# Output stages reworked: weights loaded and rows normalised during attention, residual and beta added there, one plain fp32 product

**Profiler page.** The page is one execution under the profiler, slowest core; times in us unless marked ns, Lnnn a source line. Parts: engine busy times, 40 slices in busy tenths (PEclk is TensorE's granted clock), DMA queues, the critical chain, the costliest instruction groups (busy, mean ns, idle before and its releaser), DMA issues. The chain is left out here.

```text
span 1424.8 us, 23894 instructions
## 1 busy us (share of the span) xinstructions
PE 1069.3 (75%) x7606; PEld 710.2 (50%) x7607; DVE 755.6 (53%) x1972; ACT 633.3 (44%) x1187; POOL 217.6 (15%) x299
## 2 busy tenths in 40 slices
PE   0005758888446399999999618599999996599998
PEld 0004613333335167676767417376777774435554
DVE  2366567775485422222222166488888886543332
ACT  2443436666101023333232135599899995222221
POOL 4002002223431122222222111000000002310000
PEclk9999959999765599999999858799999998799999
DMA  9942955200681100101011045843030002000000
GB/s 351 430 210 67 268 158 157 71 22 2 238 254 60 45 30 29 37 29 37 29 35 32 15 144 173 229 130 72 20 86 6 2 2 64 0 1 15 15 15 15
DMA packets 71415, 128.15 MB, mean 90 GB/s; under 512 B 18460, under 2 KB 58980, under 8 KB 68004
## 3 DMA queue, kind: packets, MB, share of 16 engines
q1 hardware_dynamic: 66820, 114.76, 25.4%
q0 software_dynamic: 4512, 12.33, 2.7%
HBM read 92.40 MB, written 34.47 MB: 89 GB/s over the span
## 5 line engine op out<-in xcount | busy, mean ns | idle before, releaser
L1036 DVE CUSTOM_DVE_ANT_0 attn_core_neg<-attn_core_ps_s,neg_rel 128x512 f32<-128x512 f32 x256 | 169.4, 688 | 34.6 <-PE attn_core_ps_s L938 34.5
L994 ACT ACTIVATE attn_core_prob<-attn_core_neg,attn_core_row_min 128x512 f32<-128x512 f32 x256 | 176.4, 720 | 22.4 <-DVE attn_core_row_min L1036 22.3
L947 PE MATMUL attn_core_ps_t<-ident,attn_core_prob 128*128 128x128 f32 x1024 | 162.0, 281 | 13.4 <-ACT attn_core_prob L994 13.3
L947 PEld LDWEIGHTS attn_core_ps_t<-ident,attn_core_prob 128*128 128x128 f32 x1024 | 117.7, 142 | 59.9 <-ACT attn_core_prob L994 47.9
L1622 ACT ACTIVATE experts_h_t<-experts_ps_t,b1c 128x128 f32<-128x128 f32 x312 | 84.9, 383 | 136.2 <-PE experts_ps_t L1573 136.2
L1580 PE MATMUL experts_ps_y<-w_all,experts_h_t 128*128 x624 | 142.9, 383 | 2.1 <-ACT experts_h_t L1622 2.1
L1561 PE MATMUL experts_ps_h<-w_all,experts_x_t 128*128 x312 | 142.3, 599 | 1.3 <-issue 0.7
L855 DVE CUSTOM_DVE_ANT_0 attn_core_junk<-attn_core_ps_s,neg_causal 128x384 bf16<-128x384 f32 (+3 forms) x256 | 113.6, 488 | 41.6 <-PE attn_core_ps_s L732 40.7
L1580 PEld LDWEIGHTS experts_ps_y<-w_all,experts_h_t 128*128 128x128 f32 x624 | 116.8, 192 | 17.4 <-issue 2.8
L1647 DVE COPY experts_h<-experts_ps_h 128x512 f32<-128x512 f32 x78 | 54.0, 692 | 130.1 <-PE experts_ps_h L1561 130.1
L813 ACT ACTIVATE attn_core_prob_t<-attn_core_ps_t 128x1024 f32<-128x1024 f32 (+1 forms) x96 | 83.9, 878 | 65.4 <-PE attn_core_ps_t L756 64.3
(11 more groups left out here) (255 smaller groups left out, 1793.4 us busy)
## 6 DMA issues: line engine op xcount, KB each, us to landing
embed_ring<-in_L_tok_weight SPq DMA_DIRECT2D x16, 2000.0 KB, 14.7
w_all<-in_L_ffn_w SPq DMA_DIRECT2D x16, 1024.0 KB, 12.8
qk_scratch<-attn_qk_parts SPq DMA_DIRECT2D x32, 384.0 KB, 3.4
attn_q<-qk_scratch SPq DMA_DIRECT2D x6, 1536.0 KB, 9.4
attn_k<-qk_scratch SPq DMA_DIRECT2D x6, 1536.0 KB, 15.5
qk_scratch<-attn_qk_parts SPq DMA_DIRECT2D x32, 256.0 KB, 3.5
qk_scratch<-attn_qk_parts SPq DMA_DIRECT2D x32, 128.0 KB, 3.5
combine_y<-y_rows SPq DMA_DIRECT2D x4, 1024.0 KB, 8.0
```

Of the source, the lines that this page charges most:

```text
L947: last = nc.tensor.transpose(ps_t[slot][:, kt * P:(kt + 1) * P], prob[:, slot, kt * P:(kt + 1) * P], ident[:])
L994: nc.scalar.activation(prob[:, slot, 0:width[i]], neg[:, slot, 0:width[i]], ACT.Exp, bias=row_min[:, slot:slot + 1], scale=-1.0).then_inc( ...
L1036: nc.vector.tensor_tensor_reduce(neg[:, slot, 0:width[i]], ps_s[n % 2][:, 0:width[i]], neg_bias[:, lo:lo + width[i]], 1.0, BIG, ALU.add, A ...
```

**Old kernel.**

| what | value |
|---|---|
| time, median of 3 runs | 1426.92 us (1424.5 to 1428.29) |
| the profiled execution's own time, its span | 1426.61 us, 1424.8 us |
| embedding | 0 to 109.8 us |
| first projection, core, output stage | from 109.8, 189.1, 365.4 us |
| routing, experts, combine | 425.4 to 839.8 us |
| second projection, core, output stage | from 839.8, 918.4, 1199.6 us |
| sign layers | 1237.0 us to the end |

**Task.**

```python
h = tok_ref(x, table)                                    # 4 x 512 tokens, 256 wide
h = h + attn0(layernorm(h))      # 16 heads of 16, causal; o @ Wo + bo, layer norm, gamma, beta
h = h + moe(layernorm(h))        # 8 experts, the best 2 of each token
h = h + attn1(layernorm(h))      # one Wqkv, bias by relative position; out @ Wout + bout
h = h + signs(layernorm(h))      # three layers with weights of +1 and -1
# the attention part, both times
q, k, v = heads(x @ Wq + bq), heads(x @ Wk + bk), heads(x @ Wv + bv)
o = softmax(q k^T / 4 + mask or bias) @ v
```

**Modification.** Projection weights are loaded in the stage ahead (embedding, combine). The projection stage computes keys and queries ahead of the values, holds two sequences' turned rows, splits straight from PSUM, and no longer writes a full fp32 copy. The core stage loads the output weights; GpSimd adds beta (or the bias) to the residual and divides the heads of three sequences by their sums there, with VectorE inverting the sums. The output stage divides only the last sequence, and uses one fp32 product. Cut to its core:

```diff
@@ embed_stage, combine_stage: SyncE, after its own loads
+                weights.load(sp)
@@ qkv_stage
-        norm, turn = Norm(st), Turn(st, F32R)
+        norm, turn = Norm(st), Turn(st, F32R, 2)
@@ GpSimd
-                nc.gpsimd.memset(v_rows[:, :, :, HD:], 1.0).then_inc(ones_set, 1)
+                pool.wait_ge(turn.row_ready, count(2 * TPS))
+                nc.gpsimd.memset(v_rows[:, :, :, HD:], 1.0).then_inc(ones_set, 1)
@@ TensorE
+                for b in range(SEQS):
+                    pe.wait_ge(turn.lo_ready, count(DC * b + DC))
+                    keys_and_queries(b)
+                    if b + 1 < SEQS:
+                        turn.on_tensor(nc, pe, b + 1, lambda j: xn[:, j, :], ident)
+                    values(b)
@@ ScalarE: one instruction for two
-                        nc.scalar.activation(full[:, k, :], ps_qk[m][:], ACT.Identity, bias=bias_q[:, m:m + 1],
-                                             scale=-0.25 if m < DC else 1.0).then_inc(qk_full, 1)
-                        act.wait_ge(stored[m], count(16 * STORES * b))
-                        nc.scalar.activation(qk_parts[:, m, 0, :], full[:, k, :], ACT.Copy).then_inc(qk_hi, 1)
+                    if b:
+                        act.wait_ge(stored[m], count(16 * STORES * b))
+                    nc.scalar.activation(qk_parts[:, m, 0, :], ps_qk[m][:], ACT.Identity, bias=bias_q[:, m:m + 1]
+                                         ).then_inc(qk_hi, 1)
@@ causal_attention_stage, attention_stage
                 stacks.load(sp, 1)
+                output.load(sp)
@@ GpSimd, spread over the steps
+                        output.shift(step).then_inc(shifted, 1)
+                        output.heads_over_sums(b, i).then_inc(normed, 1)
@@ VectorE, once for each group of four heads
+                def invert_sums(group):
+                    dve.wait_ge(o_copied, count(group + 1))
+                    nc.vector.reciprocal(output.inv[:, group // QUAD, :, group % QUAD * 4:group % QUAD * 4 + 4],
+                                         ps_back[:, :, :, HD]).then_inc(o_out, 1)
@@ rows_out_stage
+                for i in range(TPS):
+                    output.heads_over_sums(SEQS - 1, i).then_inc(row_ready, 1)
@@ TensorE
-                        for pw, px in PRODUCTS:
-                            for c in range(DC):
-                                x = (turn.hi, turn.lo)[px][:, c, j * P:(j + 1) * P]
-                                last = nc.tensor.matmul(ps_y[j][:], x, (w_hi, w_lo)[pw][:, c, :],
-                                                        start=n == 0, stop=n == 3 * DC - 1)
+                        for c in range(DC):
+                            last = nc.tensor.matmul(ps_y[j][:], x_t[:, b % 2, c, j * P:(j + 1) * P], wf[:, c, :],
+                                                    start=c == 0, stop=c == DC - 1)
+                turn(0)
+                for b in range(SEQS):
+                    if b + 1 < SEQS:
+                        turn(b + 1)
+                    project(b)
```

More of the change, by code:

```diff
@@ L298, with __init__ @@
 class Turn:
-    def __init__(self, st, dt):
+    def __init__(self, st, dt, buffers=1):
         self.dt = dt
         self.ps = [st.ps(f"turned{c}", [P, SEQ]) for c in range(DC)]
-        self.hi = st.sb("x_hi", [P, DC, SEQ], dt)
-        self.lo = st.sb("x_lo", [P, DC, SEQ], dt)
+        self.parts = [[st.sb(f"x_{x}{n}", [P, DC, SEQ], dt) for x in ("hi", "lo")] for n in range(buffers)]
+        self.hi, self.lo = self.parts[0]
         self.row_ready = st.sem("row_ready")
@@ L309, in __init__, with of @@
         self.lo_ready = st.sem("x_lo_ready")
+    def of(self, b):
+        return self.parts[0] if len(self.parts) == 1 else self.parts[b % len(self.parts)]
     def plain(self, x):
@@ L334, in on_vector, with __init__, load, wait @@
             dve.wait_ge(self.hi_ready, count(DC * b + c + 1))
-            nc.vector.tensor_tensor(self.lo[:, c, :], self.ps[c][:], self.plain(self.hi[:, c, :]),
+            hi, lo = self.of(b)
+            nc.vector.tensor_tensor(lo[:, c, :], self.ps[c][:], self.plain(hi[:, c, :]),
                                     ALU.subtract).then_inc(self.lo_ready, 1)
-def qkv_stage(nc, name, ident, resid, w_parts, b_qk, b_v, qk_scratch, v_rows, stacks):
+class Projection:
+    def __init__(self, nc, ctx, name, w_parts, b_qk, b_v):
+        sb = lambda n, shape: ctx.enter_context(nc.sbuf_tensor(f"{name}_{n}", shape, F32))
+        self.wf = sb("wf", [P, DC, 3 * D])
+        self.bias = sb("bias", [P, 2 * D // P])
+        self.bv = sb("bv", [P, D])
+        self.loaded = ctx.enter_context(nc.semaphore(f"{name}_loaded"))
+        self.w_parts, self.b_qk, self.b_v = w_parts, b_qk, b_v
+        self.loads = 0
+    def load(self, sp):
+        at = 0
+        for w in self.w_parts:
+            n = w.shape[1]
+            sp.dma_start(self.wf[:, :, at:at + n], w.rearrange("(c p) n -> p c n", p=P)).then_inc(self.loaded, 16)
+            at += n
+        at = 0
+        for v in self.b_qk:
+            for part in v.rearrange("(q h m d) -> q m d h", h=HEADS, m=DC, d=HD // DC):
+                for m in range(DC):
+                    sp.dma_start(self.bias[:, at:at + 1], part[m].unsqueeze(2)).then_inc(self.loaded, 16)
+                    at += 1
+        sp.dma_start(self.bv[:], row_on_all_partitions(self.b_v, D)).then_inc(self.loaded, 16)
+        self.loads = len(self.w_parts) + at + 1
+    def wait(self, engine):
+        engine.wait_ge(self.loaded, 16 * self.loads)
@@ L456, in project, with values @@
                         last.then_inc(qk_ps, 1)
-                with pe.Fori(0, SEQS - 1) as b:
-                    project(b, True)
-                project(SEQS - 1, False)
+                def values(b):
+                    hi, lo = turn.of(b)
+                    for j in range(TPS):
+                        pe.wait_ge(v_out, count(max(TPS * b + j - 1, 0)))
+                        n = 0
+                        for pw, px in PRODUCTS:
+                            for c in range(DC):
+                                x = (hi, lo)[px][:, c, j * P:(j + 1) * P]
+                                last = nc.tensor.matmul(ps_v[j % 2][:], x, (w_hi, w_lo)[pw][:, c, 2 * D:3 * D],
+                                                        start=n == 0, stop=n == 3 * DC - 1)
+                                n += 1
+                        last.then_inc(v_ps, 1)
@@ L465, in _ @@
-                for c in range(DC):
-                    for at in (0, D):
-                        nc.scalar.activation(in_order(w_hi, c, at), by_dim(wf, c, at), ACT.Copy).then_inc(w_hi_ready, 1)
+                weights.wait(act)
+                for i, scale in enumerate(SCALE):
+                    for c in range(DC):
+                        nc.scalar.activation(in_order(w_hi, c, i * D), by_dim(wf, c, i * D), ACT.Copy, scale=scale
+                                             ).then_inc(w_hi_ready, 1)
@@ L508, in normalise, with low_weights @@
                 def normalise(b):
-                    dve.wait_ge(turn.turned, count(b))
+                    if b:
+                        dve.wait_ge(turn.turned, count(b))
+                    dve.wait_ge(norm.rstd_ready, count(b + 1))
                     norm.rows(nc, dve, resid, lambda j: xn[:, j, :], b, turn.row_ready)
+                def low_weights():
+                    for i, scale in enumerate(SCALE):
+                        for c in range(DC):
+                            dve.wait_ge(w_hi_ready, count(DC * i + c + 1))
+                            nc.vector.scalar_tensor_tensor(
+                                out=in_order(w_lo, c, i * D), in0=by_dim(wf, c, i * D), scalar=scale,
+                                in1=in_order(w_hi, c, i * D).bitcast(F32), op0=ALU.mult, op1=ALU.subtract
+                                ).then_inc(w_lo_ready, 1)
+                    dve.wait_ge(w_hi_ready, count(5))
+                    nc.vector.tensor_tensor(w_lo[:, :, 2 * D:], wf[:, :, 2 * D:], w_hi[:, :, 2 * D:].bitcast(F32),
+                                            ALU.subtract).then_inc(w_lo_ready, 1)
@@ L512, in _ @@
+                heads = lambda x: x.rearrange("p (h d) -> p h d", d=HD)
                 norm.statistics(nc, dve, tile, 0)
                 norm.statistics(nc, dve, tile, 1)
-                dve.wait_ge(norm.rstd_ready, count(1))
                 normalise(0)
[L516 to L520, removed]
@@ L719, in _ @@
                                            pattern=[[0, len(heads)], [1, P]], channel_multiplier=-1).then_inc(masked, 1)
+                    if step < TILES:
+                        if step == 0:
+                            output.wait(pool)
+                        output.shift(step).then_inc(shifted, 1)
+                    b, i = (step - 22) // (TPS * QUAD), (step - 22) % (TPS * QUAD)
+                    if 0 <= b < SEQS - 1 and i < TPS:
+                        if i == 0:
+                            pool.wait_ge(o_out, count(QUAD * (b + 1)))
```

(154 more changed lines are left out.)

282 lines of the change are left out of this document (110 added, 172 removed).

**Outcome.** Faster: a run takes 3.5% less time than it did.

| | before | after |
|---|---|---|
| time, median | 1426.29 us (1424.5 to 1428.29) | 1377.88 us (1370.86 to 1380.66) |
| ratio, 95% interval | | 0.9653 [0.9614, 0.9692] |
| profiled execution, its span | 1426.61 us, 1424.8 us | 1377.16 us, 1375.4 us |

A forecast was written before the change was run, and what follows sets the result against it. Barriers separate the stages, so the prediction added up what each loses: 15 + 13 (projections) + 11 + 12 (output stages) - 4 (cores) = 47 us, taken as 45, giving 1382 us, range 1366 to 1398.

The forecast's parts named there:

- Projections: 15 and 13 us forecast: First and second projection: stores start at 125 instead of 134.95, read-back at about 144; gains of 15 and 13 us.
- the 30 us from the read-back to the stage's end stay: Projection stages: the time between the scratch read-back and the stage's end was taken as unchanged at 30 us.
- First output stage: net 11 us forecast: First output stage with routing: routing starts near 411 instead of 425.44, less perhaps 3 us in routing; 11 us stay.
- the new floor: First output stage: SyncE issues expert loads for 38.58 and 4.59 us before the barrier, ending at about 408.7.
- Routing was to lose 3 us: Routing: the gate weights queue behind the expert loads, costing perhaps 3 us.
- Second output stage: 12 us forecast: Second output stage: first product about 4 us in instead of 9.4, stage about 25 instead of 37.4 us; 12 us gained.
- the plain product, which the forecast set the price by: Second output stage: a plain product costs two records of 0.229 us, so 32 of them take 14.7 us.
- Cores: 2 us lost in each forecast: Both cores: 16 small inversions on VectorE and 28 GpSimd operations each, off the main chain, lose 2 us per core.
- Slower by stalls in the cores, 1460 us: Cores: VectorE's wait or GpSimd's work stalls 32 groups by 2 us each, half the projection gain lost; slower: chance 0.03.

**Why the time fell about as far as forecast, and where the sum was wrong.**

The change made the kernel 49 us faster. The main cause is that the two output stages became shorter, 60.0 to 43.8 and 37.4 to 21.9 us: work that stood in a row inside them (loads, division by the sums, residual) was moved into the cores. The second of them also gained from two buffers of rows; the first did not: with one buffer and the split product put back it took 43.8 us all the same. With the projections put back as before, the rest of the change alone was worth 30.7 us; the projections were worth the other 18.

**The forecast, 1382 us (1366 to 1398).** Measured was 1377.88. That the total came so near is partly luck, as two errors cancelled: 10 us too much in the projections, some 8 us too little in the output stages with routing.

**Projections: 15 and 13 us forecast, 8.0 and 10.0 measured.** The mechanism was right: the stores of queries and keys to DRAM start earlier (124.79 against 125 forecast), and so does the read-back behind them. The step that failed is "the 30 us from the read-back to the stage's end stay". They grew from 30.0 to 34.5 us in the first projection and from 29.1 to 33.45 us in the second. Keys and queries now go first, so the values go last; they have two PSUM banks, and VectorE frees these only after it has handled the last parts, which wait for DMA. TensorE idles 10.4 us and then computes the last two tiles at the lower of its two clocks (granted 0.50 of 2.4 GHz in the stretch from 170 to 183 us). With VectorE taking these values first, it was 30.7 and 30.8 us, and the kernel took 1371.53 us. The other 2.5 us of the first projection is a size: the read-back was put at 144 and came at 146.55, since 24 stores took 21.7 us.

**First output stage: net 11 us forecast, 15.2 measured with routing.** Before, VectorE ended the stage, at 422.8. The forecast was that its chain drops from about 12 to 6.5 us a sequence (6.32 measured), and it named the new floor: SyncE must issue the expert loads before it reaches the barrier. These issues ended at 401.08, VectorE was done at 392.5. With 6 of the 17 loads issued later, the stage fell from 43.8 to 36.35 us and the kernel took 1367.38 us, so the floor is shown. One term was mis-sized: the issues took 41.0 instead of 43.2 us. Routing was to lose 3 us because its gate weights come late. They did (first product 9.3 us into routing, 2.9 before), and routing took 58.3 us against 57.3. But in five other kernels with the same routing stage and late weights it took 55.2 to 61.3 us, and 57.3 with the weights in time, so what the lateness costs stays open, and the 15.2 us are uncertain by some 3 us.

**Second output stage: 12 us forecast, 15.5 measured.** The first product came 3.4 us into the stage (4 forecast), and its 32 products took 13.8 us (14.7 forecast); the stage was put at 25 us and took 21.9. But the plain product, which the forecast set the price by, is not what made it shorter. With the three fp32r products (a reduced form of fp32) put back and all else kept, the stage took 21.0 us and the kernel 1377.97. With one buffer of rows on top of that the stage took 27.2 us. So of the 15.5 us about 10 come from what was moved out of the stage (and from turning rows earlier), 6 from the second buffer with the order of VectorE that goes with it, and none from the plain product: other kernels with it took 20.8 to 23.2 us there. Of the 10 us about half lie ahead of the first product, where the stage had waited for its own loads; how much of the rest is the division and how much the residual was not separated.

**Cores: 2 us lost in each forecast; +2.6 and -0.9 measured.** The cause given, added work on VectorE and GpSimd, is not what the runs show. GpSimd's 18 us more in the first core lie off the path; the second core got as much and became no longer. The first core loses its time at the start: 640 KB of output weights stand ahead of the first shift rows in SyncE's queue. With these loads behind the shift rows the core took 176.8 us instead of 178.95, and 176.35 before. In eight kernels it ended 151.8 to 153.0 us after the second pair of shift rows was issued, whenever that was.

**Slower by stalls in the cores, 1460 us.** It did not happen: no stretch of the cores grew by more than the above.

**What to carry to other kernels.**

When barriers separate stages, list for each stage which engine, DMA issuing included, reaches the barrier last after the change, and not only before: here the order of two products made VectorE's last copies the new end of a stage, and the loads of a later stage became the end of another. Moving loads and elementwise work into a stage that is bound by another engine, and a second buffer between copy and product where these set the pace (the second output stage, not the first), paid; exchanging three reduced products for a plain one did not, as TensorE then set the pace of the stage. A load moved earlier takes a place in a queue: put it behind the small transfers that the stage waits for.

**What the runs showed of the hardware.**

- **A small issue close behind large loads is dear.** SyncE's issue of the 8 KB gate weights took 6.43 us when it came 2.7 us after the issues of the expert loads, and 0.30 us where six of these were issued later. In that output stage 362 GB/s were moved, and 372 to 380 in each ten microseconds from 365 to 395. The Trainium skill's page "DMA: Bandwidth & Descriptors", section "Specifications", gives about 358 GB/s as a core's limit to HBM; the trace lies above it, also where the embedding table is loaded (427 GB/s in a slice of the page of the changed kernel's profile).
- **A plain fp32 product costs more than three fp32r products.** A sequence's 8 plain products of 128x256 took 3.46 us, its 24 fp32r products 2.96 us: 0.43 against 0.123 us for one, 3.5 times, both at a granted clock of 1.00. The Trainium skill's page "FP8 and Floating Point Precision", section "TensorE Precision Notes", counts four passes for true fp32; the trace comes near it.
- **VectorE is slowed next to GpSimd when it reads two operands from SBUF.** Before the change, four operations with gamma took 4.57 us while GpSimd added and divided; after it, with GpSimd's work gone from the stage, 1.64 us. That is about half of what VectorE's chain became shorter there (from about 12 to 6.32 us a sequence). The timeline of the kernel before, and then that of the kernel after:

```profile
385.86 4.57 DVE L1202 SCALAR_TENSOR_TENSOR attn_out_y<-attn_out_y,attn_out_mv,attn_out_gamma 128x256 f32<-128x256 f32 x4
386.14 2.43 POOL L1108 TENSOR_TENSOR resid<-resid,attn_out_beta 128x1024 f32 x1
388.53 3.18 POOL L1100 TENSOR_TENSOR attn_out_rows_in<-shared,attn_out_inv_sum 128x256 f32 x4
```

```profile
386.15 1.64 DVE L1256 SCALAR_TENSOR_TENSOR attn_out_y<-attn_out_y,attn_out_mv,attn_out_gamma 128x256 f32<-128x256 f32 x4
```

  The Trainium skill's page "GPSIMD Engine Reference", section "Specifications", says that GpSimd and VectorE share SBUF interfaces and contend when VectorE has two SBUF inputs; the trace agrees. An operation with one operand in PSUM took its usual 0.42 us next to GpSimd. The timeline of the kernel before, second output stage:

```profile
1210.01 2.37 POOL L1108 TENSOR_TENSOR resid<-resid,attn_out_bias 128x1024 f32 x1
...
1210.83 0.42 DVE L1186 TENSOR_TENSOR resid<-attn_out_ps_y,resid 128x256 f32<-128x256 f32 x1 [1.89 <-PE attn_out_ps_y L1151]
```
